# Signalling by a drain behind each group of matmuls in the edge loop of a graph attention layer

## Chip, cores and metric

One core of one Trainium2 chip. The metric is the device time of the whole kernel in microseconds (us), as the median of several executions. The kernel before was run three times: 3010.62 us median, 3009.48 to 3011.06 us.

## What is computed

A graph attention layer with 6250 nodes, 200000 edges, 8 heads of 32 columns, followed by a mixture-of-experts feed-forward layer; both with a residual. Cut to the part that the change touches:

```python
h = (x @ W.T).reshape(n, H, D)
alpha = einsum('ehd,hd->eh', h[src], a_src) + einsum('ehd,hd->eh', h[dst], a_dst)
enc = relu(edge_attr @ edge_W.T + edge_b).reshape(-1, H, D)
alpha = alpha + sum(enc * h[dst], axis=-1)
alpha = where(alpha >= 0, alpha, 0.2 * alpha)
ex = exp(alpha - segment_max(alpha, dst)[dst])
out = segment_sum(h[src] * (ex / segment_sum(ex, dst)[dst])[..., None], dst) + bias
```

## The kernel before

The edges are sorted by their destination. They are cut into 440 blocks; a block has 128 rows (one per partition) of up to W = 4 edges of one destination, so 512 slots. The edge loop, `edge_loop`, takes Q = 4 blocks at a time: 110 steps, written out in full, with buffers in a ring of 4 steps. Ahead of it stands a prologue (node rows h, edge records), behind it the merge of the blocks' sums and the feed-forward layer; the change touches neither.

Each engine runs its own list of work in the order written down in its `body`, and waits on counting semaphores for the others. In a step q:

- GpSimd (POOL) issues 16 indirect DMAs (line 1001), one for each block and way, which gather the rows of the edges' sources into `src`. Ahead of each block's four it waits for `near` of the block before (line 998) and for the buffer to be free (`weighted`, line 994).
- TensorE (PE) has 18 groups of instructions in a step. `front` (four times): two pairs of matmuls that encode the edges' attributes into `p_enc` (line 1034, signal `enc` after each pair; four buffers), and one float32 matmul that picks the destinations' rows into `p_pick` (line 1041, signal `picked`; one buffer). `add_up` (four times): four float32 matmuls that add a block's weighted rows into `p_sum` (line 1062, signal `summed`; two buffers). `turn_rows` (line 1046, signal `rowT`) and `turn_back` (line 1051, signal `back`): two small transposes into parts of `p_turn`. In the trace a float32 matmul or transpose of full height is two MATMUL instructions, so `p_pick` has 2 and `p_sum` 8 per block. Each group has a weight load (LDWEIGHTS) for every matmul. The order in a step is turn_rows, front(next, 1), add_up(before, 2), turn_back, front(next, 2), add_up(before, 3), front(next, 3), add_up(this, 0), front(after next, 0), add_up(this, 1).
- ScalarE (ACT) copies `p_pick` to `near` (line 1142) and `p_sum` to `sums` (line 1163), makes the selection matrices `hot` (lines 1120, 1124) and `hotT` (1131, 1133), and takes the exponential of the scores (line 1150; it waits until all four blocks of the step before have been summed, line 1147).
- VectorE (DVE) runs `scores` (lines 1228 to 1236; it waits for all gathered rows of the step, line 1225), the products with the encoding (line 1216, waits for `near` and `enc`) and their reduction (1220), two scans (1243, 1248), `fall` (1254, waits for `back`), and the weighting of the gathered rows (`weighted`, line 1266, which waits for the exponential, and in two places for `rowT` and `back`, lines 1262 and 1264). In about half of the steps it also has a piece of other work, `expand`, for a later group of 128 blocks.
- SyncE (SP) loads the attributes, windows and selection rows two steps ahead; for the buffers it waits for `enc` and `picked` of the step four back (lines 892, 906, 915), and stores `sums`.

Some of PE's waits stand as instructions of their own on its sequencer (EVENT_SEMAPHORE), the others on the first weight load of a group. The sequencer runs ahead of the array: while one group streams, the next group's waits and weight loads are already issued.

Of the kernel before, what the change touches and what calls it, by code (L numbers as in the profile page):

```python
# [10 lines left out]
D, H, HD = 256, 8, 32  # L11
# [16 lines left out]
W = 4  # L28
SLOTS = P * W
Q = 16 // W  # L30
PAIRS = W // 2
# [13 lines left out]
ROW = D + H  # L45
# [755 lines left out]
def straight(k):  # L801
    return Step(k).of(k // RING, k % RING)


def edge_loop(nc, a, scr, keep):

    with Scope(nc) as m:
        attrT = m.sb("attrT", [KE, RING, Q, SLOTS], BF16)
        flags = m.sb("flags_in", [Q * H, RING, P + 1])
        win = m.sb("win", [P, RING, Q, TABROW])  # L810
        src = m.sb("src_in", [P, RING, Q, W, TABROW])
        apart = m.sb("apart", [P, P])
        hot = m.sb("hot", [P, RING, Q, P])
        hotT = m.sb("hotT", [P, RING, Q, P])
# [6 lines left out]
        row_top = m.sb("row_top", [P, Q, H])  # L821
        run = m.sb("run", [Q * H, P])
        tops = m.sb("tops", [Q * H, 2, P])
        below = m.sb("below", [P, Q, W, H])
        weighted = m.sb("weighted", [P, Q, W, ROW])
# [22 lines left out]
        p_enc = [m.ps(f"p_enc{i}", [P, 2, D]) for i in range(4)]  # L848
        p_pick = m.ps("p_pick", [P, 512])
        p_turn = m.ps("p_turn", [P, 512])  # L850
        p_sum = [m.ps(f"p_sum{i}", [P, 512]) for i in range(2)]
        p_near = p_pick[:, 0:TABROW]
        p_rowT, p_back = p_turn[0:Q * H, 0:P], p_turn[:, 2 * P:2 * P + Q * H]
# [12 lines left out]
        s = {n: m.sem("l_" + n) for n in names}  # L866
# [3 lines left out]
        def steps(body, last):  # L870


            for k in range(STEPS - 2):
                body(straight(k))
            last()
# [144 lines left out]
        @block.tensor  # L1020
        def _(pe):
            def front(q, b):

                n = q.s * Q + b
                some = b or q.since(1)
                if b == 0:
                    pe.wait_ge(s_attr[q.par], 48 * (q.turn + 1))
                for half in range(PAIRS):
                    if PAIRS * b + half >= len(p_enc) or q.since(1):
                        pe.wait_ge(s["prod"], PAIRS * n + half + 1 - len(p_enc))  # L1030
                    for j in range(2):
                        k = 2 * half + j
                        slots = attrT[:, q.par, b, :].rearrange("c (r k) -> c k r", k=W)[:, k, :]
                        last = nc.tensor.matmul(p_enc[(PAIRS * b + half) % len(p_enc)][:, j, :], slots, keep["expander"][:, :], start=True, stop=True)  # L1034
                    last.then_inc(s["enc"], 1)
                if some:
                    pe.wait_ge(s["near"], n)
                if b == 0:
                    pe.wait_ge(s["hotT"], q.s + 1)
                    pe.wait_ge(s_win[q.par], 16 * Q * (q.turn + 1))  # L1040
                nc.tensor.matmul(p_near, hotT[:, q.par, b, :], win[:, q.par, b, :], start=True, stop=True).then_inc(s["picked"], 1)  # L1041

            def turn_rows(q):
                if q.since(1):
                    pe.wait_ge(s["below"], q.s)
                nc.tensor.transpose(p_rowT, row_top[:, :, :].rearrange("p q h -> p (q h)"), keep["ident"][:, :]).then_inc(s["rowT"], 1)  # L1046

            def turn_back(q):
                pe.wait_ge(s["tops"], q.s + 1)
                nc.tensor.sem_inc(s["waited_by_pe"], 1)  # L1050
                nc.tensor.transpose(p_back, tops[:, q.par, :], keep["ident"][0:Q * H, 0:Q * H]).then_inc(s["back"], 1)  # L1051

            def add_up(q, b):
                n = q.s * Q + b
                pe.wait_ge(s["hot"], n + 1)
                pe.wait_ge(s["weighted"], n + 1)
                if b == 0:
                    pe.wait_ge(s["own_weight"], q.s + 1)
                if b > 1 or q.since(1):
                    pe.wait_ge(s["sums"], n - 1)  # L1060
                for k in range(W):
                    last = nc.tensor.matmul(p_sum[b % 2][:, 0:ROW], hot[:, q.par, b, :], weighted[:, b, k, :], start=(k == 0), stop=(k == W - 1))  # L1062
                last.then_inc(s["summed"], 1)

            def turn_table(group, k):

                if group:
                    pe.wait_ge(s["rows_out"], group)
                if group or k:
                    pe.wait_ge(s["rows_turned"], (W + 1) * group + k)  # L1070
                nc.tensor.transpose(p_turn[:, P:2 * P], ro[:, k, :], keep["ident"][:, :]).then_inc(s["rows_up"], 1)

            def body(q, ahead=2):

                n, before = q.next(), q.prev()
                group, u = divmod(q.s - RING, turn)
                pe.wait_ge(s["row_top"], q.s + 1)
                if 0 <= group < GROUPS - 1 and 0 <= u - TURNED_AT <= W:
                    turn_table(group + 1, u - TURNED_AT)
                turn_rows(q)  # L1080
                if ahead:
                    front(n, 1)
                if q.since(1):
                    add_up(before, 2)
                turn_back(q)
                if ahead:
                    front(n, 2)
                if q.since(1):
                    add_up(before, 3)
                if ahead:  # L1090
                    front(n, 3)
                add_up(q, 0)
                if ahead > 1:
                    front(n.next(), 0)
                add_up(q, 1)

            def last():
                body(straight(STEPS - 2), 1)
                body(straight(STEPS - 1), 0)
                for b in range(2, Q):  # L1100
                    add_up(straight(STEPS - 1), b)

            for k in range(W + 1):
                turn_table(0, k)
            for b in range(Q):
                front(straight(0), b)
            front(straight(1), 0)
            steps(body, last)
# [942 lines left out]
```

## Time and profile before

| What | Value |
|---|---|
| median of three runs | 3010.62 us (3009.48 to 3011.06) |
| the profiled execution's own time | 3006.12 us |
| its span, first to last instruction | 3004.4 us |
| ahead of the first step's row maximum | 219.2 us |
| edge loop, first to last row maximum (109 step lengths) | 2238.3 us |
| behind it (last block sums, merge, feed-forward) | 546.9 us |
| PE busy in the edge loop | 1715.75 us |
| DVE busy in the edge loop | 1930.95 us |
| ACT busy in the edge loop | 774.78 us |
| POOL busy in the edge loop | 1674.21 us |
| TensorE's granted clock in the edge loop | 0.85 of full |

How to read it: the edge loop is three quarters of the time, and no engine is busy all through it, so the waits between engines have to be read beside the busy times. [...] A MATMUL row runs from the start of its reads to its modelled end, so the rows of matmuls that follow each other closely overlap.

### The profile page before, as it was taken

The numbers are of one execution on the slowest core, as the hardware profiler recorded it, in microseconds if no ns is written. First come the engines' busy times: TensorE is split into PE (matmuls) and PEld (weight loads), VectorE is DVE, ScalarE is ACT, GpSimd is POOL, SyncE is SP. The second block draws the span as 40 slices with busy tenths as digits, with TensorE's granted clock in tenths as the row PEclk, the third lists the DMA queues.
The fourth block names the chain that finished last, engine by engine and source line by source line (L and its number), as shares of the span: only waits on it lengthen the run. The fifth ranks groups of instructions, "written<-read, shape, count | busy, mean of one in ns | idle before, by whom it ended". The sixth has DMA issues, their size and how long they took to land. (4 is left out here: it accounts for less than half of the span.)

```text
span 3004.4 us, 35755 instructions
## 1 busy us (share of the span) xinstructions
PE 2239.1 (75%) x8662; PEld 1523.2 (51%) x8662; DVE 2280.0 (76%) x3578; ACT 1026.7 (34%) x2822; POOL 1909.1 (64%) x2042
## 2 busy tenths in 40 slices
PE   0827777777777777777777777778777762879997
PEld 0604455544445445444444445445444441768886
DVE  7858888888888998887888898888887873612223
ACT  2703333333333333333333333333333320623332
POOL 2927777777777777777777777777777754371000
PEclk9958888888988888888889888788888885589999
DMA  8436666666666666666666666566666632110000
GB/s 262 175 103 178 179 187 181 176 174 199 191 191 182 179 189 183 172 183 194 191 190 184 177 191 181 170 186 203 182 191 180 182 119 67 47 32 14 21 18 33
DMA packets 240722, 468.64 MB, mean 156 GB/s; under 512 B 57466, under 2 KB 148268, under 8 KB 240288
## 3 DMA queue, kind: packets, MB, share of 16 engines
q0 software_dynamic: 90000, 262.14, 31.7%
q1 hardware_dynamic: 149696, 204.29, 21.3%
q8 instruction: 60, 0.98, 0.1%
q14 instruction: 118, 0.97, 0.1%
q10 hardware_dynamic: 848, 0.26, 0.0%
HBM read 379.04 MB, written 87.41 MB: 155 GB/s over the span
## 5 line engine op out<-in xcount | busy, mean ns | idle before, releaser
L1001 POOL DMA_INDIRECT src_in<-t_node_rows,row_src x1760 | 1685.6, 958 | 610.7 <-issue 495.8
L1062 PE MATMUL p_sum<-weighted,hot 128*128 128x264 f32 x3520 | 1095.3, 465 | 368.7 <-issue 256.8
L1062 PEld LDWEIGHTS p_sum<-weighted,hot 128*128 128x128 f32 x3520 | 771.1, 228 | 678.8 <-issue 358.7
L1216 DVE SCALAR_TENSOR_TENSOR prod<-p_enc,near 128x512 f32<-128x512 f32 x880 | 561.1, 677 | 91.6 <-ACT near L1142 88.8
L1266 DVE TENSOR_TENSOR weighted<-src_in,p_turn 128x1024 f32<-128x1024 f32 x440 | 533.5, 1213 | 95.7 <-PE p_turn L1051 59.1
L1220 DVE TENSOR_REDUCE dots<-prod 128x32 f32<-128x1024 f32 x440 | 536.8, 1220 | 15.1
L1163 ACT COPY sums<-p_sum 128x264 f32<-128x264 f32 x440 | 164.5, 374 | 731.2 <-PE p_sum L1062 725.8
L1041 PE MATMUL p_pick<-win,hotT 128*128 128x272 f32 x880 | 362.8, 498 | 11.7 <-ACT hotT L1133 7.6
L1142 ACT COPY near<-p_pick 128x272 f32<-128x272 f32 x440 | 169.8, 386 | 549.2 <-PE p_pick L1041 549.2
L1034 PE MATMUL p_enc<-expander,attrT 30*128 30x256 bf16 x1760 | 308.6, 300 | 0.3 <-DVE prod L1216 0.3
L1034 PEld LDWEIGHTS p_enc<-expander,attrT 30*128 30x128 bf16 x1760 | 174.0, 121 | 112.9 <-issue 77.8
L1041 PEld LDWEIGHTS p_pick<-win,hotT 128*128 128x128 f32 x880 | 146.5, 209 | 114.9 <-issue 101.4
L1920 DVE TENSOR_TENSOR acc<-acc,p_y 128x256 f32 (+1 forms) x49 | 20.6, 421 | 218.0 <-PE p_y L1733 208.7
L1723 PE MATMUL p_up<-x2T,w 128*128 (+2 forms) x800 | 174.9, 377 | 10.0 <-DMA b<-in_L_ffn_b 10.0
L1120 ACT ACTIVATE apart<-node_at,row_near 128x128 f32<-128x128 f32 x440 | 176.4, 401 | 0.0
L1733 PE MATMUL p_y<-w,act_h 128*128 128x256 f32 x784 | 173.1, 379 | 0.0
L1723 PEld LDWEIGHTS p_up<-x2T,w 128*128 128x128 f32 x800 | 150.7, 192 | 30.4 <-DMA b<-in_L_ffn_b 10.1
L1733 PEld LDWEIGHTS p_y<-w,act_h 128*128 128x128 f32 x784 | 148.9, 190 | 20.2
L1800 ACT ACTIVATE act_h<-p_up,b 128x256 f32<-128x256 f32 (+1 forms) x200 | 91.7, 468 | 158.3 <-PE p_up L1723 157.4
L1124 ACT ACTIVATE hot<-apart 128x128 f32<-128x128 f32 x440 | 136.2, 310 | 14.0
L1046 PE MATMUL p_turn<-ident,row_top 128*32 128x128 f32 x110 | 32.5, 295 | 140.3 <-DVE row_top L1236 140.3
L1228 DVE TENSOR_TENSOR raw<-dots,src_in 128x128 f32<-128x128 f32 x110 | 32.3, 294 | 116.6 <-DMA src_in<-t_node_rows,row_src 115.0
(347 smaller groups left out, 1697.3 us busy)
## 6 DMA issues: line engine op xcount, KB each, us to landing
win<-t_node_rows SPq DMA_DIRECT2D x440, 136.0 KB, 3.0
t_block_sums<-sums SPq DMA_DIRECT2D x110, 528.0 KB
src_in<-t_node_rows,row_src POOLq DMA_INDIRECT x1760, 2.8
hotT<-t_block_places SPq DMA_DIRECT2D x110, 256.0 KB, 4.4
attrT<-t_block_attr SPq DMA_DIRECT2D x330, 36.0 KB
t_node_rows<-out_rows SPq DMA_DIRECT2D x49, 136.0 KB, 1.7
x<-in_x SPq DMA_DIRECT2D x4, 1536.0 KB, 25.2
out_x<-x SPq DMA_DIRECT2D x48, 128.0 KB
```

The lines of the kernel that those rows point to most:

```text
L1001: pool.indirect_dma_start(src[:, q.par, b, k, :], None, scr["rows"], bass.IndirectOffsetOnAxis(ap=row_src[:, group % 2, k, at_block:at_blo ...
L1034: last = nc.tensor.matmul(p_enc[(PAIRS * b + half) % len(p_enc)][:, j, :], slots, keep["expander"][:, :], start=True, stop=True)
L1041: nc.tensor.matmul(p_near, hotT[:, q.par, b, :], win[:, q.par, b, :], start=True, stop=True).then_inc(s["picked"], 1)
L1062: last = nc.tensor.matmul(p_sum[b % 2][:, 0:ROW], hot[:, q.par, b, :], weighted[:, b, k, :], start=(k == 0), stop=(k == W - 1))
L1120: nc.scalar.activation(apart[:, :], keep["node_at"][:, :], ACT.Abs, bias=row_near[:, group % 2, at_block:at_block + 1]).then_inc(s["apart" ...
L1142: nc.scalar.copy(near[:, q.par, b, :], p_near).then_inc(s["near"], 1)
L1163: nc.scalar.copy(sums[:, q.par, b, :], p_sum[b % 2][:, 0:ROW]).then_inc(s["sums"], 1)
L1216: nc.vector.scalar_tensor_tensor(prod[:, 2 * half:2 * half + 2, :], p_enc[(PAIRS * b + half) % len(p_enc)][:, :, :], 0.0, near[:, q.par, b ...
L1220: nc.vector.tensor_reduce(dots[:, q.par, b, :, :].rearrange("p k h -> p (k h)"), prod[:, :, :].rearrange("p k (h d) -> p (k h) d", h=H), A ...
L1266: nc.vector.tensor_tensor(heads(weighted[:, b, :, 0:D]), heads(src[:, q.par, b, :, 0:D]), spread(p_weight[:, b, :, :], HD), ALU.mult).then ...
L1723: last = nc.tensor.matmul(p_up[n % 4][:, 0:cols], w1[:, k, i, f * P:(f + 1) * P], x, start=(i == 0), stop=(i == 1))
L1733: last = nc.tensor.matmul(p_y[u][:, :], act_h[:, b, n, u * P:(u + 1) * P], w2[:, k, f, :], start=(n == 0), stop=(n == TOPK * hidden - 1))
```

## The change

Every group of TensorE's instructions in the edge loop signalled by an increment on its last matmul. Now the matmul carries none; a drain instruction behind the group, which waits until the engine has finished everything before it, carries the increment. The matmuls, their order, the waits ahead of the groups and the semaphores' counts stay. `turn_table` (line 1071) and everything outside the loop stay as they were.

```diff
@@ front
                     for j in range(2):
                         k = 2 * half + j
                         slots = attrT[:, q.par, b, :].rearrange("c (r k) -> c k r", k=W)[:, k, :]
-                        last = nc.tensor.matmul(p_enc[(PAIRS * b + half) % len(p_enc)][:, j, :], slots, keep["expander"][:, :], start=True, stop=True)
-                    last.then_inc(s["enc"], 1)
+                        nc.tensor.matmul(p_enc[(PAIRS * b + half) % len(p_enc)][:, j, :], slots, keep["expander"][:, :], start=True, stop=True)
+                    nc.tensor.drain().then_inc(s["enc"], 1)
...
-                nc.tensor.matmul(p_near, hotT[:, q.par, b, :], win[:, q.par, b, :], start=True, stop=True).then_inc(s["picked"], 1)
+                nc.tensor.matmul(p_near, hotT[:, q.par, b, :], win[:, q.par, b, :], start=True, stop=True)
+                nc.tensor.drain().then_inc(s["picked"], 1)
@@ turn_rows
-                nc.tensor.transpose(p_rowT, row_top[:, :, :].rearrange("p q h -> p (q h)"), keep["ident"][:, :]).then_inc(s["rowT"], 1)
+                nc.tensor.transpose(p_rowT, row_top[:, :, :].rearrange("p q h -> p (q h)"), keep["ident"][:, :])
+                nc.tensor.drain().then_inc(s["rowT"], 1)
@@ turn_back
-                nc.tensor.transpose(p_back, tops[:, q.par, :], keep["ident"][0:Q * H, 0:Q * H]).then_inc(s["back"], 1)
+                nc.tensor.transpose(p_back, tops[:, q.par, :], keep["ident"][0:Q * H, 0:Q * H])
+                nc.tensor.drain().then_inc(s["back"], 1)
@@ add_up
                 for k in range(W):
-                    last = nc.tensor.matmul(p_sum[b % 2][:, 0:ROW], hot[:, q.par, b, :], weighted[:, b, k, :], start=(k == 0), stop=(k == W - 1))
-                last.then_inc(s["summed"], 1)
+                    nc.tensor.matmul(p_sum[b % 2][:, 0:ROW], hot[:, q.par, b, :], weighted[:, b, k, :], start=(k == 0), stop=(k == W - 1))
+                nc.tensor.drain().then_inc(s["summed"], 1)
```

## Rows read from the trace of the kernel before

**Rows 1.** POOL in the edge loop: one timeline row, and who ended its waits (total, times, longest).

```profile
1201.58 0.95 POOL L1001 DMA_INDIRECT src_in<-t_node_rows,row_src  x1 [0.30 <-issue]
...
POOL src_in L1001 <- DVE weighted L1266: 39.7, 113, 2.6
POOL src_in L1001 <- ACT near L1142: 28.7, 58, 1.9
```

**Rows 2.** Step pitch by line 1236; the loop's window (length, PE, PEld, DVE, ACT, POOL, PEclk).

```profile
L1236 DVE TENSOR_REDUCE row_top<-score x110: 373/376/378, 219.2 to 2457.5; 128x32 f32<-128x128 f32 x110
...
219.20:2457.50 2238.30, 1715.75 (x6315) 1088.23 (x6315) 1930.95 (x2772) 774.78 (x2287) 1674.21 (x1748) 0.85 0.63 184
```

**Rows 3.** Who ended DVE's waits in the edge loop (total, times, longest).

```profile
DVE raw L1228 <- DMA src_in<-t_node_rows,row_src: 107.9, 63, 5.5
DVE prod L1216 <- ACT near L1142: 74.2, 139, 1.1
DVE weighted L1266 <- PE p_turn L1051: 55.7, 76, 1.0
DVE weighted L1266 <- ACT p_turn L1150: 31.2, 52, 1.2
```

**Rows 4.** Windows of four single steps (length, PE, PEld, DVE, ACT, POOL, PEclk).

```profile
755.40:774.30 18.90, 14.58 (x65) 9.44 (x63) 16.41 (x24) 7.11 (x21) 14.19 (x15) 1.00 0.71 201
...
1159.50:1178.90 19.40, 14.78 (x60) 9.24 (x58) 18.21 (x28) 7.12 (x21) 14.83 (x16) 0.91 0.64 189
1178.90:1200.30 21.40, 17.09 (x59) 11.06 (x58) 18.37 (x27) 7.11 (x21) 15.69 (x17) 0.76 0.62 177
1200.30:1220.90 20.60, 16.28 (x59) 10.46 (x59) 18.38 (x27) 7.11 (x21) 15.21 (x17) 0.83 0.61 180
```

**Rows 5.** Windows of 2 us within the last of these steps, same columns.

```profile
1204.00:1206.00 2.00, 0.60 (x3) 0.57 (x4) 1.97 (x5) 0.31 (x1) 1.61 (x2) 1.00 0.75 238
1206.00:1208.00 2.00, 2.00 (x7) 1.43 (x5) 1.97 (x4) 0.00 (x0) 1.39 (x3) 0.54 0.40 115
...
1212.00:1214.00 2.00, 2.00 (x9) 1.41 (x8) 1.78 (x2) 0.17 (x1) 1.65 (x2) 0.75 0.32 91
```

**Rows 6.** PE's timeline in the step that kept the full clock (start, length, idle before).

```profile
757.01 0.62 PE L1034 MATMUL p_enc<-expander,attrT 30*128 30x256 bf16 x4
757.56 0.72 PE L1041 MATMUL p_pick<-win,hotT 128*128 128x272 f32 x2
760.41 2.02 PE L1062 MATMUL p_sum<-weighted,hot 128*128 128x264 f32 x8 [2.12 <-issue]
...
764.74 2.02 PE L1062 MATMUL p_sum<-weighted,hot 128*128 128x264 f32 x8 [1.04 <-issue]
```

**Rows 7.** PE's timeline in the last step of rows 4.

```profile
1205.40 3.12 PE L1062 MATMUL p_sum<-weighted,hot 128*128 128x264 f32 x8 [2.13 <-issue]
1208.44 0.31 PE L1051 MATMUL p_turn<-ident,tops 32*128 32x32 f32 x1
1208.58 1.04 PE L1034 MATMUL p_enc<-expander,attrT 30*128 30x256 bf16 x4
1209.54 1.28 PE L1041 MATMUL p_pick<-win,hotT 128*128 128x272 f32 x2
1210.61 3.13 PE L1062 MATMUL p_sum<-weighted,hot 128*128 128x264 f32 x8
```

**Rows 8.** The page's group of line 1034 (busy in all, mean ns of one).

```profile
L1034 PE MATMUL p_enc<-expander,attrT 30*128 30x256 bf16 x1760 | 308.6, 300 | 0.3 <-DVE prod L1216 0.3
```

**Rows 9.** The drain at the loop's end, and PE's matmuls up to it.

```profile
L807 PEldq DRAIN x1: 3028/3028/3028, 2475.1 to 2475.1; - x1
...
2473.66 4.39 PE L1062 MATMUL p_sum<-weighted,hot 128*128 128x264 f32 x19
```

**Rows 10.** From a producer's end to PE's start: row maximum and its transpose.

```profile
1201.34 0.38 DVE L1236 TENSOR_REDUCE row_top<-score 128x32 f32<-128x128 f32 x1
...
1201.78 0.29 PE L1046 MATMUL p_turn<-ident,row_top 128*32 128x128 f32 x1 [1.04 <-DVE row_top L1236]
```

## Prediction
> **What bounds the kernel now.** I read the loop's window first, then the waits of POOL and of DVE, then single steps, then PE's own timeline.
>
> The change touches only the edge loop. The row maxima give its pitch: (2457.5 - 219.2) / 109 = 20.53 us a step [rows 2]. POOL issues a gather every 0.95 + 0.30 = 1.25 us, 16 a step, so it can't do a step in less than 20.0 us. In the whole loop it waited only 39.7 + 28.7 us for others, some 0.3 of each wait being its usual gap [rows 1]. POOL is thus one floor, at 20.0. It is not the only one: DVE waited 107.9 us for gathered rows, but also 74.2 + 55.7 + 31.2 = 161 us for results that come from PE directly or through ACT [rows 3]. Per step that is 0.99 us of slack against POOL and 1.48 us of waiting for PE. Without the first, a step's chain through DVE, PE and ACT is 20.53 - 0.99 = 19.5 us, half a microsecond under POOL's floor. The two nearly balance, so half a microsecond a step can be hidden, not more.
>
> Single steps show what sets PE's share. Three steps in which DVE has the same work (18.21 to 18.38 us busy) last 19.4, 20.6 and 21.4 us, at a granted clock of 0.91, 0.83 and 0.76 [rows 4]. A clock c means that 2 x (1 - c) of the step was spent at the lower level: 3.5, 7.0 and 10.3 us. So each microsecond at the lower level costs about 2.0 / 6.8 = 0.3 us of the step. A step without DVE's additional work stayed at 1.00 and took 18.9 us. Over the loop the clock is 0.85, so about 6.2 us a step are spent low [rows 2]. In the step that starts at 1200.3 the clock fell behind a stretch in which PE was busy 0.60 of 2.00 us, and came back within 1212 to 1214, after PE had run without a gap from 1206 on [rows 5].
>
> **The drains by themselves.** A step gets 4 x (2 + 1 + 1) + 2 = 18 drains, 1980 in all. A drain can't shorten anything by itself, as it only adds a wait. The program has one on PE already, behind the loop: it ended at 2475.1 + 3.03 = 2478.1, the last matmul at 2473.66 + 4.39 = 2478.05 [rows 9]. So a drain ends about 0.05 us behind the matmul (bounds 0 and 0.13, from the rounding), and the signal comes that much later. Behind it the next group's wait instructions, weight load and matmul start. From a producer's end to PE's start the nearest row has 1201.78 - (1201.34 + 0.38) = 0.06 us [rows 10]. I take 0.1 us from matmul's end to the next start, 0.05 to 0.25 as bounds (the upper one for groups with wait instructions of their own, which the sequencer today does ahead). What is lost is this and the overlap that the groups have today:
>
> - p_sum to the transpose: 1205.40 + 3.12 - 1208.44 = 0.08 of overlap, 0.18 lost; transpose to p_enc: 0.17, 0.27 lost; p_enc to p_pick: 0.08, 0.18 lost; p_pick to p_sum: 0.21, 0.31 lost [rows 7]. At the full clock p_enc to p_pick is 0.07, about the same [rows 6]. I put p_sum to p_enc like p_sum to the transpose, 0.18.
> - Within `front`, pair to pair: a matmul lasts 0.300, but 308.6 / 1760 = 0.175 of the engine [rows 8], an overlap of 0.125; 0.23 lost.
>
> **On the path.** In the step of rows 7, PE waits 2.13 us ahead of add_up(before, 2) for DVE, which hides the drains of the groups before it (p_rowT and front(next, 1)). If that cover went, they would cost 0.18 + 0.23 + 0.18. From 1205.40 PE then runs without a gap to the pick of front(next, 3), and DVE's next products, the exponential (L1150) and POOL's last four gathers wait for pieces of it. On that path lie: 0.18 + 0.27 + 0.23 + 0.18 + 0.31 + 0.18 + 0.23 + 0.18 = 1.76, with the last signal's 0.05 some 1.8 us a step (bounds 1.4 and 3.0, with 0.05 and 0.25 at each of the eight borders). The rest of PE's step waits for `hot` and `weighted` and is costed at nothing; that is true only while PE has such gaps. SyncE's loads hang on `enc` and `picked` of four steps back: 0.05 us later there costs nothing.
>
> **The clock.** The larger term. The falls stay, as they follow PE's wait for the row maximum and for `weighted`. The rise came in an unbroken run of p_pick and p_sum [rows 5, 7], and drains put a hole at each border in just such runs. No row shows a rise in a run with holes. Bounds: fewer falls (the last rival), or no rise at all (the whole step low). I take one block more, as it is the next p_sum that offers the next long run: at the lower level p_enc 0.96, p_pick 1.07 [rows 7], p_sum 8 x 0.45 = 3.6 (estimated from the pick's two), and 0.9 of holes, together 6.5 us a step. At 0.3 that is 2.0 us.
>
> [...]
>
> **Sum.** 19.54 + 1.81 + 1.95 = 23.3 us a step, well above POOL's 20.0, so the slack of 0.99 is used up. Less 20.53 that is 2.77 us, and x 109 it is 302 us. The profiled execution took 3006.1 us, 1.7 us more than its span, and the median is 4.5 us above it: 3006.1 + 302 = 3308 for such an execution, 3312 us for the median.
>
> **Rivals.**
>
> *The clock stays as it is.* Then 19.5 + 1.8 = 21.3, 0.8 us a step, some 90 us: 3100 us; with the bounds 1.4 and 3.0, 3055 to 3225. For it: no hole is longer than about 0.3 us, and PE's idle stretches ahead of the fall are 2.13 us long. Chance 0.22.
>
> [...]
>
> *The clock hardly rises any more.* A block at the lower level is 0.96 + 1.07 + 3.6 = 5.6; four of them, the transposes and 18 holes of 0.2 make 22.5 + 0.4 + 3.7 = 26.6, up to 29 if PE still waits 2.1 us for each row maximum: 6 to 8.5 us a step, 3670 to 3940 us. For it: every run of matmuls longer than one block's p_sum is broken. Against it: p_sum itself stays whole. Chance 0.14.
>
> *All hidden.* At the full clock PE waits 2.12 and 1.04 us ahead of two of its p_sum groups [rows 6], more than the holes before them. If most steps behave like that one, POOL's floor of 20.0 stays the bound and the time is within 6 us of 3010. Against it: 30% of the loop is at the lower level. Chance 0.08.
>
> *Faster.* If stretching PE's short bursts fills the stretch ahead of 1206 enough that the clock does not fall there, steps go to POOL's floor: 0.5 us x 109 = 55 us, 2955 us. It decides once less than about half of the present low time is left, for then the 0.3 x 3.1 = 0.9 us and the slack of 0.99 pay for the 1.8 of holes. Against it: a drain adds no matmul, it only takes density away. Chance 0.06.
>
> **How the numbers follow.** Forecast 0.50, with its own range of 3225 to 3425 (low time up by 4 to 10 us a step). The range of 3060 to 3620 holds it whole, most of the unchanged clock's, and the part of the third case in which some rises remain: 0.50 + 0.18 + 0.11, about 0.8. Below 0.2% (6 us) a measurement can't tell a difference, though the three runs lie closer. Faster 0.06, same 0.08, slower 0.86.
>
> **What would show it.** Right: drains of PE on lines 1035 to 1066; POOL's waits for `near` far above 28.7 us; DVE's waits for `near` and p_turn together two to three times 161 us; the wait for gathered rows falling from 107.9 to below 50; a granted clock of 0.72 to 0.77 in the loop. Wrong: a clock of 0.85 with DVE's waits up by more than 200 us (the holes were sized too small), or a clock near 0.75 with a pitch under 21.5 (low time costs less than 0.3).

## The result and the profile after

The kernel with the drains takes 3136.89 us (median of nine runs, 3122.19 to 3162.36), beside 3010.84 us for the kernel before (ten runs, 3007.01 to 3013.19). The ratio is 1.0418 (95% interval 1.0391 to 1.0445): 126 us slower. The profiled execution took 3117.96 us, 111.8 more than the one of before; it lies 19 us under the median, and the runs after the change spread by 40 us where those of before spread by 6. The readings below explain the profiled execution. What the other runs have beyond it goes mostly with the clock: the granted clock of the whole kernel is 0.842 in the profiled execution, 0.836 in the median one and 0.822 in the slowest. The trace's records of the granted clock have two values, 1.0 and 0.5 of full speed (184 records after, 198 before). With 2 x (1 - clock) of the span as the time at the lower level, as in the prediction, that is 985, 1028 and 1125 us (the records of the profiled execution add up to 984.5), and a straight line through all eleven runs that list a clock has 0.28 us of the kernel's time for each us at the lower level.

**The loop has all of it.** The row maxima and the loop's window (length, PE, PEld, DVE, ACT, POOL, PEclk) of the kernel after, to be held against [rows 2]:

```profile
L1239 DVE TENSOR_REDUCE row_top<-score x110: 373/377/379, 219.1 to 2567.7; 128x32 f32<-128x128 f32 x110
```

```profile
219.10:2567.70 2348.60, 1883.05 (x6315) 1048.13 (x6315) 1931.49 (x2771) 785.62 (x2287) 1669.84 (x1748) 0.84 0.60 175
```

A step takes (2567.7 - 219.1) / 109 = 21.55 us instead of 20.53, that is 1.01 more, and 109 x 1.01 = 110 us. The number of matmuls is that of before, and DVE, ACT and POOL are busy for as long as before to within 11 us. The granted clock is 0.84, hardly under the 0.85 of [rows 2].

**Who waits.** Who ended DVE's waits in the loop, and then POOL's (total, times, longest), as in [rows 3] and [rows 1]:

```profile
DVE prod L1219 <- ACT near L1145: 171.9, 240, 2.2
DVE raw L1231 <- DMA src_in<-t_node_rows,row_src: 68.2, 41, 5.3
DVE weighted L1269 <- PEq L1054: 66.4, 64, 1.6
DVE weighted L1269 <- ACT p_turn L1153: 56.3, 50, 1.5
DVE weighted L1269 <- PEq L1048: 19.2, 11, 1.9
```

```profile
POOL src_in L1001 <- ACT near L1145: 173.7, 176, 2.9
POOL src_in L1001 <- DVE weighted L1269: 29.1, 82, 1.9
```

"PEq" is PE's sequencer: the drain now releases DVE where a matmul did. DVE's waits for PE's results, directly or through ACT, add up to 171.9 + 66.4 + 56.3 + 19.2 = 313.8 us, against 161.1 in [rows 3]: 1.40 us more a step. Its wait for gathered rows fell from 107.9 to 68.2, so 0.36 us a step of the slack was used. 1.40 - 0.36 = 1.04 is the growth of the step, to 0.03 us. POOL's wait for `near`, 28.7 us in [rows 1], is 173.7: POOL leads in fewer steps than before.

**What a drain does at a border.** The drains (count, shortest / median / longest ns) and PE's timeline in a stretch in which the clock came back (start, length, idle before), to be held against [rows 6] and [rows 7]:

```profile
L1035 PEldq DRAIN  x880: 224/382/1040, 185.5 to 2552.5; - x176
...
L1042 PEldq DRAIN  x440: 562/702/1297, 194.7 to 2553.0; - x147
...
L1066 PEldq DRAIN  x440: 1867/2020/3862, 230.2 to 2586.3; - x147
```

```profile
1211.01 3.86 PE L1065 MATMUL p_sum<-weighted,hot 128*128 128x264 f32 x8 [0.23 <-issue]
1215.09 0.37 PE L1047 MATMUL p_turn<-ident,row_top 128*32 128x128 f32 x1 [0.23 <-issue]
1215.55 0.88 PE L1034 MATMUL p_enc<-expander,attrT 30*128 30x256 bf16 x4
1216.51 0.72 PE L1041 MATMUL p_pick<-win,hotT 128*128 128x272 f32 x2
1217.46 2.02 PE L1065 MATMUL p_sum<-weighted,hot 128*128 128x264 f32 x8 [0.23 <-issue]
1219.71 0.22 PE L1053 MATMUL p_turn<-ident,tops 32*128 32x32 f32 x1 [0.23 <-issue]
1220.01 0.88 PE L1034 MATMUL p_enc<-expander,attrT 30*128 30x256 bf16 x4
1220.97 0.72 PE L1041 MATMUL p_pick<-win,hotT 128*128 128x272 f32 x2
1221.92 2.02 PE L1065 MATMUL p_sum<-weighted,hot 128*128 128x264 f32 x8 [0.23 <-issue]
1224.02 0.88 PE L1034 MATMUL p_enc<-expander,attrT 30*128 30x256 bf16 x4
```

A drain's own length is only the time for which it stands behind its group (2.02 us behind a p_sum of 2.02). What counts is the border. 1215.55 + 0.88 = 1216.43, and the pick starts at 1216.51: a hole of 0.08 us where [rows 6] had an overlap of 0.07. Ahead of a group that has a wait instruction of its own on the sequencer the hole is 0.23. The single instructions show why (start and end, us):

```
MATMUL  p_pick, the second    1216.836 to 1217.229
DRAIN   L1042                 1216.549 to 1217.251
EVENT_SEMAPHORE L1063         1217.351 to 1217.402
LDWEIGHTS p_sum, the first    1217.428 to 1217.614
MATMUL  p_sum, the first      1217.459
```

The drain ends 0.02 us behind the matmul, and only then the wait, the weight load and the matmul of the next group are issued one after the other; before, they were issued while the group streamed (in the step of [rows 7] the second p_pick runs from 1210.155 to 1210.816, and p_sum's first weight load starts at 1210.157). Four p_enc take 0.88 instead of the 0.62 of [rows 6]: the border between the two pairs costs 0.26. A transpose is one MATMUL instruction in the trace (110 on line 1047 for 110 transposes); the float32 matmuls are two (880 on line 1041 for 440 p_pick).

**The clock.** Windows of 2 us ahead of that stretch, same columns as the loop's window:

```profile
1204.00:1206.00 2.00, 2.00 (x5) 1.59 (x6) 1.89 (x3) 1.90 (x5) 0.94 (x1) 0.50 0.84 271
1206.00:1208.00 2.00, 1.80 (x5) 0.85 (x4) 2.00 (x3) 0.15 (x1) 1.59 (x2) 0.50 0.72 205
...
1212.00:1214.00 2.00, 2.00 (x6) 1.57 (x5) 1.76 (x2) 0.00 (x0) 1.65 (x2) 0.50 0.28 84
1214.00:1216.00 2.00, 1.63 (x5) 0.36 (x4) 0.48 (x1) 0.38 (x1) 1.39 (x3) 0.60 0.33 102
1216.00:1218.00 2.00, 1.66 (x7) 0.94 (x8) 1.77 (x4) 0.69 (x2) 0.73 (x1) 1.00 0.50 137
```

Here the clock rose at about 1215.6, after a run that the drains had broken at each border. This is a long stay at the lower level; the trace's records of the granted clock, counted over the loop, show what it was on the whole (a stay is a time at the lower level, and a fall is counted for each stay):

```
                       before    after
time at lower level     668.2    734.1  us
its share of the loop   0.299    0.313
falls                      96       89
mean stay                6.96     8.25  us
stays over 12 us            7       19
stays under 4 us           24       49
```

That is 6.1 us a step before and 6.7 after: 0.6 more. Two things oppose each other. There are more long stays, but also more short ones and fewer falls, and the idle time of PE shrank. Who ended PE's longest waits, before and after:

```profile
PE p_sum L1062 <- issue: 255.4, 235, 2.3
PE p_turn L1046 <- DVE row_top L1236: 132.1, 93, 10.5
PE p_sum L1062 <- ACT hot L1124: 103.9, 124, 2.0
```

```profile
PE p_sum L1065 <- DVE weighted L1269: 154.8, 189, 1.9
PE p_turn L1047 <- DVE row_top L1239: 67.3, 70, 9.1
PE p_sum L1065 <- issue: 61.6, 245, 0.3
```

PE arrives later at each group, so it finds its inputs ready more often. With the smaller rows of the same view, PE's waits add up to 524.3 us before. After, those that are not the drains' holes (the "issue" rows, none over 0.3 us) add up to 235.0. So 2.65 us a step of PE's own idle time are used up, much more than the 0.36 of DVE's wait for rows.

### The profile page after: what moved, and what is told of

Its sections match the earlier page's. It is cut to its first block and busy times, and to the rows that moved or that the text cites. A ratio compares the mean times of both kernels' runs of the same rounds, so it can differ in the third digit from the quotient of the medians.

```text
span 3116.2 us, 37735 instructions
## 1 busy us (share of the span) xinstructions
PE 2406.1 (77%) x8662; PEld 1480.9 (48%) x8662; DVE 2281.9 (73%) x3578; ACT 1037.5 (33%) x2822; POOL 1905.1 (61%) x2042
## 5 line engine op out<-in xcount | busy, mean ns | idle before, releaser
L1065 PE MATMUL p_sum<-weighted,hot 128*128 128x264 f32 x3520 | 1114.0, 470 | 221.6 <-DVE weighted L1269 159.5
L1034 PE MATMUL p_enc<-expander,attrT 30*128 30x256 bf16 x1760 | 382.5, 300 | 87.7 <-issue 25.3
L1041 PE MATMUL p_pick<-win,hotT 128*128 128x272 f32 x880 | 352.4, 486 | 62.6 <-issue 25.1
L1034 PEld LDWEIGHTS p_enc<-expander,attrT 30*128 30x128 bf16 x1760 | 124.6, 116 | 364.7 <-issue 309.9
L1041 PEld LDWEIGHTS p_pick<-win,hotT 128*128 128x128 f32 x880 | 144.9, 207 | 188.0 <-issue 176.3
L1726 PE MATMUL p_up<-x2T,w 128*128 (+2 forms) x800 | 174.9, 377 | 11.6 <-DMA b<-in_L_ffn_b 11.6
L1153 ACT ACTIVATE p_turn<-below 128x128 f32<-128x128 f32 x110 | 30.9, 281 | 214.6 <-PEq L1066 214.5
```

The costliest lines, as they stand in the source:

```text
L1726: last = nc.tensor.matmul(p_up[n % 4][:, 0:cols], w1[:, k, i, f * P:(f + 1) * P], x, start=(i == 0), stop=(i == 1))
```

## The experiments

Twelve kernels were run. Three theories stood at first: the holes at the borders lie on the path, and slack hides the first of them; the signal, which now comes with the drain, is what costs; or the clock is. Where an expectation uses letters, P, S and C are these three in order. P+, further down, says that the holes find cover (idle time in which a hole costs nothing) once the clock is at its full level, and H says that the height of the matmuls in TensorE's wait decides whether the clock stays up. The table has each kernel's median, its ratio to the kernel before as run beside it, the pitch of its steps from the row maxima, and from the records of the clock the share of the loop at the lower level and the number of falls. The last three columns are those of the one profiled execution, which is the fastest run of the change (3117.96 us) and of e8_after_fill (3190.94), and the slowest of e5_hole_only (3148.86) and e6_double (3264.61).

| Kernel | drains | us | ratio (95% interval) | pitch, us | low share | falls |
|---|---|---|---|---|---|---|
| before | 0 | 3010.84 | 1 | 20.53 | 0.299 | 96 |
| after | 1980 | 3136.89 | 1.0418 (1.0391 to 1.0445) | 21.55 | 0.313 | 89 |
| e1_enc | 880 | 3029.98 | 1.0061 (1.0041 to 1.0080) | 20.68 | 0.272 | 93 |
| e2_pick | 440 | 3026.34 | 1.0040 (1.0025 to 1.0055) | 20.74 | 0.321 | 97 |
| e3_sum | 440 | 3034.22 | 1.0066 (1.0045 to 1.0088) | 20.74 | 0.313 | 106 |
| e4_turns | 220 | 3028.43 | 1.0057 (1.0038 to 1.0076) | 20.66 | 0.300 | 100 |
| e11_all_but_enc | 1100 | 3067.76 | 1.0193 (1.0173 to 1.0213) | 21.10 | 0.337 | 89 |
| e5_hole_only | 1980 | 3131.56 | 1.0391 (1.0352 to 1.0430) | 21.78 | 0.307 | 92 |
| e6_double | 3960 | 3247.57 | 1.0766 (1.0714 to 1.0817) | 22.89 | 0.376 | 191 |
| e7_before_fill | 0 | 3023.46 | 1.0047 (1.0026 to 1.0069) | 20.69 | 0.293 | 95 |
| e8_after_fill | 1980 | 3226.88 | 1.0741 (1.0694 to 1.0788) | 22.18 | 0.317 | 110 |
| e9_before_tall | 0 | 2986.85 | 0.9937 (0.9920 to 0.9954) | 20.31 | 0.143 | 70 |
| e12_before_tall9 | 0 | 2989.62 | 0.9944 (0.9927 to 0.9961) | 20.38 | 0.136 | 68 |
| e10_after_tall | 1980 | 3035.10 | 1.0093 (1.0073 to 1.0114) | 20.80 | 0.118 | 53 |

### One part of the change at a time: e1_enc, e2_pick, e3_sum, e4_turns

Each is the kernel before with one part of the change, as in its diff ("..." stands for what is left out of a line):

```diff
@@ e1_enc: front, 8 drains a step
-                    last.then_inc(s["enc"], 1)
+                    nc.tensor.drain().then_inc(s["enc"], 1)
@@ e2_pick: front, 4 a step
-...win[:, q.par, b, :], start=True, stop=True).then_inc(s["picked"], 1)
+...win[:, q.par, b, :], start=True, stop=True)
+                nc.tensor.drain().then_inc(s["picked"], 1)
@@ e3_sum: add_up, 4 a step
-                last.then_inc(s["summed"], 1)
+                nc.tensor.drain().then_inc(s["summed"], 1)
@@ e4_turns: turn_rows and turn_back, 2 a step
-...keep["ident"][:, :]).then_inc(s["rowT"], 1)
+...keep["ident"][:, :])
+                nc.tensor.drain().then_inc(s["rowT"], 1)
...
-...keep["ident"][0:Q * H, 0:Q * H]).then_inc(s["back"], 1)
+...keep["ident"][0:Q * H, 0:Q * H])
+                nc.tensor.drain().then_inc(s["back"], 1)
```

> Drains only behind the pairs of p_enc matmuls (880 of the 1980); the other groups signal by their last matmul. Theory P (holes on TensorE's path, at an unchanged clock): four of the eight borders on the path get a hole, 0.82 us of the 1.81 a step; as the whole change made 1.81 into 1.01 us a step, this gives about 0.45 us a step, 45 to 55 us, a ratio of 1.015 to 1.018, and the loop's clock stays at 0.84 to 0.85. Theory S (the later signal costs, not the hole): DVE needs enc long after it is there, so nothing, 0.998 to 1.003. Theory C (the lower clock costs): a ratio above 1.005 only with a loop clock under 0.84.

> Drains only behind the p_pick matmul (440). Theory P: one border on the path, p_pick to p_sum, 0.31 us, and the signal 0.05: about 0.2 us a step, 20 us, 1.005 to 1.009. Theory S: ACT's copy to near, DVE's products and POOL's gathers wait for this signal, so this part costs the most of the four, more than 40 us, over 1.013. Theory C: above 1.005 only with a loop clock under 0.84.

> Drains only behind the eight p_sum matmul instructions of a block (440). Theory P: two borders on the path, p_sum to the transpose and p_sum to p_enc, 0.36 us: about 0.2 us a step, 20 us, 1.005 to 1.009. Theory S: only the exponential waits for this signal on the path, 0.05 us a step, 5 us, 1.000 to 1.003. Theory C: above 1.005 only with a loop clock under 0.84.

> Drains only behind the two transposes of a step (220). Theory P: one border on the path, transpose to p_enc, 0.27 us: about 0.15 us a step, 15 us, 1.003 to 1.007. Theory S: DVE waits for both signals at once, 0.1 us a step, 11 us, 1.002 to 1.005. Theory C: above 1.005 only with a loop clock under 0.84.

The drains behind p_enc alone cost 18 us, far less than the 45 to 55 that were expected; the others cost 12 to 20. The four ratios add up to 1.0224, some 67 us, and all parts together cost 126. P's ranges hold for e3_sum and e4_turns, and the other two parts came out below them. S is out for e2_pick, which should have cost over 40 us by it and cost 12; for e4_turns P and S are not told apart. A cost that grows faster than its parts is what cover looks like: a part alone falls into idle time, and takes the cover from the next one. In e1_enc that was PE's own idle time: DVE's wait for rows is 103.4 us there, beside 107.9 before, while its waits for PE rose from 161.1 to 186.0 only. C needs a loop clock under 0.84 for a ratio above 1.005, and e1_enc had 0.86 and e4_turns 0.85: e1_enc has fewer microseconds at the lower level than the kernel before (612.5 beside 668.2) and is still slower.

### All parts but one: e11_all_but_enc

The change without its p_enc part: `front` keeps `last.then_inc(s["enc"], 1)`, all other drains stay. Against the change:

```diff
-                    nc.tensor.drain().then_inc(s["enc"], 1)
+                    last.then_inc(s["enc"], 1)
```

> Drains behind every group but the p_enc pairs (1100 of 1980). The four parts alone cost 18, 12, 20 and 17 us, 67 in all, against 126 for the whole. Theory cover (slack against POOL and TensorE's gaps hide the first holes, the later ones cost in full): taking the p_enc drains from the whole gives back much more than the 18 us that they cost alone, 45 to 75 us, a ratio of 1.017 to 1.027. Rival (the parts add up, and the rest comes from the clock): gives back about 18 us, 1.035.

Taking these 880 drains out of the whole gives back 69 us (3136.89 - 3067.76); alone they cost 18. The ratio lies in the range expected of cover, and not at the 1.035 of parts that add up. These are the same instructions at the same borders, so the difference is what lies around them. The low share is larger here (0.337) than in the change, and the time is shorter.

### The hole without the later signal: e5_hole_only

All drains stay, but the increments are back on the last matmuls, as in the kernel before; one of the five places, against the change:

```diff
-                nc.tensor.drain().then_inc(s["summed"], 1)
+                last.then_inc(s["summed"], 1)
+                nc.tensor.drain()
...
```

> All 1980 drains, but the increment is back on the last matmul of each group: the hole stays, the later signal goes. Theory P: nearly the whole loss stays; only the 0.05 us of later signal, at four or five places a step, comes back: 1.035 to 1.042 against the kernel before. Theory S: the loss goes, 1.000 to 1.010.

1.0391 (1.0352 to 1.0430) beside 1.0418 (1.0391 to 1.0445) for the change: no difference that the intervals show, and by them the later signal has at most some 22 of the 126 us. What costs in the main is that the sequencer stands at the drain, not that the signal comes with it. That agrees with the 0.02 us by which the drain ends behind the matmul. Without an increment on it the drain ends 0.05 us behind, and PE's timeline of e5_hole_only has holes of 0.11, and of 0.21 with a wait instruction, where the change has 0.08 and 0.23.

### Two drains behind each group: e6_double

One of the five places, against the change:

```diff
+                nc.tensor.drain()
                 nc.tensor.drain().then_inc(s["summed"], 1)
...
```

> Two drains behind each group, the second with the increment: 3960 drains. Theory P: the second drain finds an empty engine, so it adds only its own time and its send, estimated at 0.03 to 0.07 us at each of eight borders on the path, 0.25 to 0.55 us a step, 25 to 60 us more than the change: 1.050 to 1.062 against the kernel before. If the drain itself were the cost, and not the lost overlap, the loss would double: 1.08.

It costs 111 us more than the change, almost as much as the first drains did: near the 1.08 that was expected if a drain itself costs, not the 1.050 to 1.062 if it only waits. The second drain's record and PE's timeline:

```profile
L1036 PEldq DRAIN  x880: 13/13/136, 185.9 to 2699.2; - x176
```

```profile
1299.57 0.40 PE L1034 MATMUL p_enc<-expander,attrT 30*128 30x256 bf16 x2 [0.16 <-issue]
1300.13 0.40 PE L1034 MATMUL p_enc<-expander,attrT 30*128 30x256 bf16 x2 [0.16 <-issue]
1300.69 0.72 PE L1042 MATMUL p_pick<-win,hotT 128*128 128x272 f32 x2 [0.16 <-issue]
1301.72 3.68 PE L1069 MATMUL p_sum<-weighted,hot 128*128 128x264 f32 x8 [0.31 <-issue]
```

The record is 13 ns, but each border is 0.08 us wider: 0.16 and 0.31 where the change has 0.08 and 0.23. 18 x 0.08 = 1.44 us a step, and the pitch grew by 22.89 - 21.55 = 1.35. That is between two profiled executions 147 us apart, the slowest run of e6 and the fastest of the change; the 111 us between the medians are 1.02 a step. The clock has a share in it: the low time went from 734 to 939 us, 1.9 a step, which at the prediction's 0.3 is 0.6. How the 1.35 divides between the two was not settled. The falls doubled to 191, and 150 of the stays were shorter than 4 us. The four runs of e6 have a clock of 0.818 to 0.827, those of the change 0.822 to 0.842: with the second drain the clock did move. The change itself, with holes of 0.08 and 0.23 us, had fewer falls than the kernel before, 89 beside 96.

### Filling PE's wait with 30-row matmuls: e7_before_fill, e8_after_fill

To move the clock without the drains, 12 bf16 matmuls of 30 rows and 240 columns were put into each step ahead of add_up(·, 2)'s wait for `weighted`, where PE idles and the clock falls [rows 5, 7]. Their results go to unused columns of p_sum and are read by nothing. For this the wait for `sums` moved ahead of the other waits of add_up, in every block. e7 is the kernel before with them, e8 the changed one.

```diff
+                if b > 1 or q.since(1):
+                    pe.wait_ge(s["sums"], n - 1)
+                if b == 2:
+                    for _ in range(12):
+                        nc.tensor.matmul(p_sum[b % 2][:, 272:512], keep["expander"][:, 0:P], keep["expander"][:, 0:240], start=True, stop=True)
                 pe.wait_ge(s["hot"], n + 1)
                 pe.wait_ge(s["weighted"], n + 1)
...
-                if b > 1 or q.since(1):
-                    pe.wait_ge(s["sums"], n - 1)
```

> The kernel before, with 12 additional bf16 matmuls of 240 columns a step, whose results nobody reads, ahead of the wait for the weighted rows of block 2, where TensorE stood idle 2.1 us. They cost 1.2 us of idle time at the full clock. Theory P+ (with the clock at its full level both the waits and the holes find cover): the clock falls less often, loop clock above 0.92, DVE's waits for results of TensorE halve from 161 us, pitch 20.1 to 20.3, ratio 0.986 to 0.994. Rival: the clock does not follow, or what it gives back is hidden by POOL: 0.998 to 1.005.

> The changed kernel with the same 12 additional matmuls a step. Theory P+: holes at the full clock lie mostly in TensorE's own gaps (2.12 and 1.04 us in the step that kept the full clock): loop clock above 0.92, ratio 1.000 to 1.015 against the kernel before, so 80 us or more of the change's 126 come back. Rival: the holes cost the same at either clock: 1.030 to 1.045.

Theory P+ missed in both. The rival held for e7 (1.0047 in 0.998 to 1.005), and e8 lies above all of its ranges. The clock hardly followed: 95 falls beside 96, 0.849 to 0.858 over the whole kernel in e7's five runs beside 0.842 to 0.848 in the eight of before, and the loop's window of e7 has the 0.85 of before (below it, two rows of PE's timeline):

```profile
219.20:2474.00 2254.80, 1878.94 (x7611) 1212.47 (x7611) 1931.49 (x2772) 774.89 (x2287) 1673.08 (x1748) 0.85 0.63 182
```

```profile
1190.63 2.22 PE L1059 MATMUL p_sum<-expander 30*128 30x240 bf16 x12
1192.87 3.86 PE L1065 MATMUL p_sum<-weighted,hot 128*128 128x264 f32 x8
```

In this step PE was busy up to its p_sum, and p_sum still took 3.86 us instead of 2.02: the clock fell at 1191.05, while the fill ran. Where the clock stays at its full level through the fill, the 12 matmuls take 1.40 us (72 of e7's 110 steps), and 2.58 where all of it is at the lower one. So filling the wait did not by itself keep the clock up. The same matmuls cost 14 us in the kernel before and, by the medians, 90 in the changed one, which agrees with lost cover. The 90 is rough: e8's four runs go from 3190.94 to 3242.28 us, and the lower two alone give 66 and a ratio of 1.064.

### The same place with 128-row matmuls: e9_before_tall, e12_before_tall9, e10_after_tall

As e7 and e8, but with 7 float32 matmuls of 128 rows and 128 columns (14 MATMUL instructions); e12 has 9 of them. Results are again unread.

```diff
+                    for _ in range(7):
+                        nc.tensor.matmul(p_sum[b % 2][:, 272:400], keep["ident"][:, :], keep["node_at"][:, :], start=True, stop=True)
```

> The kernel before, with 7 additional float32 matmuls of 128 rows by 128 columns a step (14 MATMUL instructions, about 1.5 us at the full clock), whose results nobody reads, at the same place as the 12 bf16 matmuls of 30 rows, which left the number of falls as it was (95 and 96). Theory H (only matmuls over the array's whole height hold the clock up): the falls drop to a third or less, loop clock above 0.93, DVE's waits for TensorE's results from 161 us to under 60, pitch 20.05 to 20.25 as POOL's gathers then bound the loop, ratio 0.984 to 0.992. Rival (additional work in that place doesn't hold the clock up, of whatever height): loop clock 0.83 to 0.86, ratio 1.003 to 1.010.

> The kernel before with 9 instead of 7 additional float32 matmuls of 128 rows a step (18 MATMUL instructions, about 1.9 us at the full clock, in an idle stretch of 2.1 us). With 7 the loop's clock was 0.93 and the ratio 0.994. If the clock's remaining falls are still worth something: clock above 0.95, pitch 20.1 to 20.25, ratio 0.988 to 0.992. If the longer filler starts to delay the p_sum behind it as much as the clock gives back: 0.993 to 0.998.

> The changed kernel with the same 7 additional matmuls of 128 rows a step. Theory H and cover (at the full clock the holes lie in TensorE's own gaps): loop clock above 0.92, ratio to the kernel before 0.990 to 1.010. If the holes cost the same at the full clock: 1.025 to 1.045 with a clock above 0.92. If the clock is not held: clock 0.83 to 0.86 and 1.06 to 1.08, as with the 30-row matmuls.

e9 moved the clock: 0.93, with the low time down from 668 to 316 us, and it is the fastest kernel of the study, 0.9937 (0.9920 to 0.9954). That is less than the 0.984 to 0.992 expected, and 70 falls were left where a third of 96 had been expected; what shrank most is the mean stay, from 6.96 to 4.51 us. e12's two more matmuls bring nothing: 0.9944 (0.9927 to 0.9961). Loop window, two rows of PE's timeline, and DVE's waits of e9:

```profile
219.20:2432.70 2213.50, 1734.13 (x7827) 1220.25 (x7827) 1925.16 (x2768) 775.85 (x2287) 1674.79 (x1750) 0.93 0.64 186
```

```profile
1196.69 3.07 PE L1059 MATMUL p_sum<-node_at,ident 128*128 128x128 f32 x14
1199.60 1.95 PE L1065 MATMUL p_sum<-weighted,hot 128*128 128x264 f32 x8
```

```profile
DVE raw L1231 <- DMA src_in<-t_node_rows,row_src: 220.0, 94, 7.1
DVE weighted L1269 <- PE p_turn L1051: 20.0, 18, 1.8
DVE prod L1219 <- ACT near L1145: 8.8, 43, 0.3
...
DVE weighted L1269 <- ACT p_turn L1153: 1.4, 2, 1.2
```

In this step the clock had fallen at 1196.08 and came back at 1199.50, at the end of the fill; p_sum behind it runs at 1.95. In steps in which the clock stays at its full level through the fill, the 14 instructions take 1.72 us (42 of e9's steps), and e12's 18 take 2.17. DVE now waits for rows (220.0) and hardly for PE (20.0 + 8.8 + 1.4 = 30.2). Its waits for PE fell by 1.20 us a step and its wait for rows rose by 1.03, as at 20.31 the step has come close to POOL's floor of 20.0 (16 gathers at 1.25 us [rows 1]). So 352 us less at the lower level give only some 24 us. Against e9, the same with the drains (e10: window, DVE's waits):

```profile
219.10:2485.90 2266.80, 1875.98 (x7827) 1159.78 (x7827) 1931.08 (x2771) 786.50 (x2287) 1674.04 (x1749) 0.94 0.62 181
```

```profile
DVE raw L1234 <- DMA src_in<-t_node_rows,row_src: 119.6, 63, 7.1
DVE prod L1222 <- ACT near L1148: 105.5, 219, 0.8
DVE weighted L1272 <- PEq L1054: 82.5, 52, 3.4
```

This is the reading that bears most on the account. At a clock of 0.93 to 0.94 on both sides the drains raise DVE's waits for PE from 30.2 to 188.0 us, 1.45 us a step; without the fill it was 1.40. So the added wait does not come from a low clock. That a hole costs the same at any clock is not shown by it, as the fill itself takes part: between e7 and e8 the same waits rise from 174.9 to 386.3 us, 1.94 a step. But in e10 the slack takes 220.0 - 119.6 = 100.4 us of it, 0.92 a step, instead of 0.36, and the step grows by 20.80 - 20.31 = 0.49 instead of 1.01. The drains cost 3035.10 - 2986.85 = 48 us in this kernel and 126 in the one without the fill. In time, 1.0093 lies in the range expected of cover (0.990 to 1.010), not in that of holes that cost the same at the full clock (1.025 to 1.045).

## Why the prediction was right in direction and wrong in size

The direction and the range (3060 to 3620) held; the forecast of 3312 was 175 us too high. By its own steps:

- **The holes: sized nearly right, 0.2 us too low.** Eight borders were to lose 1.76 us. Held against [rows 6, 7], the rows of after give: p_sum to transpose 0.31, transpose to p_enc 0.25, pair to pair 0.26, p_enc to p_pick 0.15, p_pick to p_sum 0.44, p_sum to p_enc 0.16, pair 0.26 and p_enc to p_pick 0.15, together 1.98. Each was put down as 0.1 us and the lost overlap; measured it is 0.08, or 0.23 with a wait instruction, which is near the upper bound that the prediction named for such groups. The later signal of 0.05 measured 0.02, and e5_hole_only shows that it costs nothing that can be seen.
- **The slack: used by less than was said.** All 0.99 us a step was to be used up; DVE's wait for rows fell by 0.36 only. Against that, 1.40 us reached DVE, not 1.81. The prediction took a mean step; the loop has steps that wait for rows and steps that do not. By the gaps ahead of `raw` and the row maxima of both traces, 39 of the 109 steps had DVE waiting over 0.3 us for rows before and after, and these grew by 0.30 us on the mean; the 44 that waited so in neither grew by 1.42, and the 24 that did so only before by 1.57. And PE's waits shrank by 2.65 us a step, so the ten borders that were costed at nothing met lost cover too; the 1.40 can't be divided among the borders. The two errors offset each other: 1.81 - 0.99 = 0.82, and 1.40 - 0.36 = 1.04.
- **The clock: the step that failed.** "I take one block more", 6.5 us a step more at the lower level, 1.95 us of the sum. The low time grew by 0.6 us a step; at the same 0.3 that is 0.18 us. The 0.3 itself agrees with the 0.28 of the eleven runs. In the median run the lower clock lasts 1028 - 985 = 43 us longer than in the profiled one, so there the term is at most 0.3. The premise, "No row shows a rise in a run with holes", was an absence in the kernel before, where the runs had no holes; after it, the clock rises in such runs. "The falls stay" missed too, in the other direction: 96 became 89, while PE's wait for the row maximum went from 132.1 to 67.3 us. The clock's mean of 0.84 is far from the 0.72 to 0.77 forecast.
- **The sum with the clock's term as measured** is 19.54 + 1.81 + 0.18 - 20.53 = 1.00 us a step, 109 us; the profiled loop grew by 110. That they meet so closely is luck, as the two errors of the slack offset each other.

Of the rivals, the one in which the clock stays as it is, with 3100 us and 0.22, came nearest: its step of 21.3 is 0.25 short of the 21.55 measured, and the 0.18 of the clock is most of that. What it says of the clock nearly holds for the change itself: 0.299 of the loop low before, 0.313 after. Of the signs named, POOL's wait for `near` came (173.7), DVE's waits for PE rose 1.95 times, just under the "two to three times", and the wait for rows stayed above 50 (68.2). Of the signs of being wrong, the clock stayed where the first has it (0.84 for 0.85), but DVE's waits rose by 152.7 us and not by more than 200.

That the forecast chose the middle of two bounds for the clock, and gave it half the chance, is where it went wrong: the nearer rows were the idle stretches of 1.04 and 2.13 us ahead of the falls [rows 7, 10], beside which the holes of 0.08 and 0.23 are small.

**Open.** Why long stays and short stays both became more frequent, and what moves the clock in a run with holes: the doubled drains doubled the falls, the single ones did not. What made the 128-row fill work and the 30-row fill fail: they differ in rows, in type and in length (3.07 us, most of it at the lower clock, in the step shown, and 2.22 for the other), and no run changed one of these alone. Why the clock differs from run to run after the change (0.822 to 0.842).

## What to carry to other kernels

Put the increment on the last matmul. A drain behind a group of TensorE's matmuls cost the overlap with the next group plus 0.08 us here, or 0.23 where the next group has a wait instruction of its own, since the sequencer can no longer issue ahead; the first such holes vanished in idle time and the later ones cost more, so a part tried alone (18 us here) says little of what it costs in the whole (69). Where TensorE idles once a step at a known place and its clock falls there, a few unread matmuls of full height ahead of the wait can be worth a try: here 0.6%, until the next floor. The forecast of the clock from one step's rows was ten times too large here (1.95 us for 0.18); a term with bounds as wide as these is better put near the change that the nearest rows bear out.

## What the runs showed of the hardware that was not expected

- A second drain, with nothing left to wait for, has a record of 13 ns (median of e6_double's line 1036) and makes the border 0.08 us wider (0.16 for 0.08).
- The change's drains end 0.02 us behind the last matmul's modelled end (0.05 in e5_hole_only, where the matmul has the increment); the cost lies behind it: in the border read above, 0.10 us to the next wait instruction, its 0.05, and 0.06 to the next matmul's start.
- The granted clock did not simply follow how long TensorE was busy: 12 more bf16 matmuls of 30 rows a step left 95 falls of 96, 14 float32 MATMULs of 128 rows left 70 and halved the time at the lower level, 668 to 316 us.
- With a second drain, and holes of 0.16 and 0.31 us, the falls doubled to 191 and the mean stay shortened to 4.92 us, while with one drain, and holes of 0.08 and 0.23 us, there were 89 falls.
- Eleven runs of the same kernel spread by 44 us with their granted clock (0.842 to 0.822), at 0.28 us of time for each us at the lower level.
